# Row maxima of three batches turned by one narrow transpose and sent into the query operand by small transfers

**Profiler page.** How to read it: one execution, slowest core, us unless ns; L and a number is a source line. 1 busy time by engine, 2 the same in 40 slices (tenths; PEclk the granted TensorE clock), 3 DMA queues, 4 the chain that set the end, 5 groups by cost and what they waited for, 6 DMA issues and landing times.

```text
span 290.3 us, 5462 instructions
## 1 busy us (share of the span) xinstructions
PE 276.7 (95%) x1703; PEld 183.5 (63%) x1703; DVE 212.1 (73%) x433; ACT 164.2 (57%) x241; POOL 193.6 (67%) x221
## 2 busy tenths in 40 slices
PE   7999999888999999999999999999999999999994
PEld 2699995566877777787777777775333333433342
DVE  2988898769777778767767786665777888885233
ACT  2659999245433333343333333336999779879861
POOL 3267997588766766798577866435758888888200
PEclk9689999799999999999999999999999999999999
DMA  7999899675554444426444455311799999999923
GB/s 214 390 400 373 294 301 402 238 241 162 181 170 157 145 144 148 145 75 217 136 146 149 126 174 144 111 72 47 254 286 284 171 225 188 159 229 180 178 87 145
DMA packets 27702, 57.25 MB, mean 197 GB/s; under 512 B 3095, under 2 KB 3224, under 8 KB 27420
## 3 DMA queue, kind: packets, MB, share of 16 engines
q1 hardware_dynamic: 19408, 37.49, 35.6%
q0 software_dynamic: 7728, 18.62, 30.7%
q10 hardware_dynamic: 540, 0.80, 0.8%
HBM read 38.29 MB, written 18.61 MB: 196 GB/s over the span
## 4 chain that ended last, share of the span: by engine, by line
PE 80%; DVE 9%; DMA 3%; ACT 3%; issue 3%; ACTq 1%; POOL 0%; POOLq 0%
PE ps_l L1372 37%; PE ps_o L1292 8%; PE ps_l L1261 7%; PE ps_l L1350 6%; PE ps_l L1188 6%; PE ps_r L1237 3%; PE ps_r L1213 3%; PE ps_l L1172 2%; DMA w_split<-in_L_ffn_b_gate_dram 2%; ACT probs L782 2%; DVE row_max L1013 2%; PE ps_r L1225 2%; DMA row_in<-xn_rows,gather_i 1%; DVE hot_row L972 1%; PE ps_r L1226 1%
## 5 line engine op out<-in xcount | busy, mean ns | idle before, releaser
L1372 PE MATMUL ps_l<-w_split,t_hi 128*128 x312 | 100.1, 402 | 1.3 <-ACT t_hi L743 1.1
L1013 DVE TENSOR_REDUCE row_max<-ps_r 128x1 f32<-128x512 f32 x112 | 73.1, 683 | 9.9 <-PE ps_r L1237 9.7
L609 POOL TENSOR_TENSOR row_mid<-row_mid,bias_o 128x512 f32<-128x512 f32 x39 | 51.5, 1322 | 37.0 <-ACT row_mid L748 37.0
L748 ACT ACTIVATE row_mid<-row_mid 128x512 f32<-128x512 f32 x39 | 24.7, 633 | 84.5 <-DVE row_mid L1039 84.5
L782 ACT ACTIVATE probs<-ps_l 128x1024 f32<-128x1024 f32 (+1 forms) x63 | 62.2, 1017 | 10.9 <-PE ps_l L1261 10.4
L1372 PEld LDWEIGHTS ps_l<-w_split,t_hi 128*128 128x128 f32 x312 | 55.8, 188 | 11.8 <-issue 2.0
L1372 PE MATMUL ps_l<-w_split,t_lo 128*128 x156 | 61.3, 393 | 0.0
L643 POOL DMA_INDIRECT acc<-expert_rows,slots_i x32 | 49.7, 1552 | 14.7 <-issue 8.7
L1039 DVE TENSOR_TENSOR row_mid<-ps_l,bias_e 128x512 f32<-128x512 f32 x39 | 27.0, 691 | 30.9 <-PE ps_l L1372 30.8
L584 POOL DMA_INDIRECT row_in<-xn_rows,gather_i x39 | 40.9, 1049 | 9.1 <-issue 3.7
L1372 PEld LDWEIGHTS ps_l<-w_split,t_lo 128*128 128x128 f32 x156 | 29.3, 188 | 6.5
(11 more groups left out here) (213 smaller groups left out, 411.3 us busy)
## 6 DMA issues: line engine op xcount, KB each, us to landing
expert_rows<-row_mid SPq DMA_DIRECT2D x39, 256.0 KB, 2.0
xn_rows<-row_mid SPq DMA_DIRECT2D x16, 256.0 KB, 4.4
w_split<-in_L_ffn_W_e_dram SPq DMA_DIRECT2D x8, 512.0 KB, 5.2
w_split<-in_L_ffn_W_e_dram SPq DMA_DIRECT2D x4, 1024.0 KB, 11.0
acc<-in_L_attn_x_dram SPq DMA_DIRECT2D x16, 256.0 KB, 6.3
out_dram<-res SPq DMA_DIRECT2D x16, 256.0 KB, 4.2
row_in<-in_L_attn_x_dram SPq DMA_DIRECT2D x8, 256.0 KB, 5.9
w_split<-in_L_attn_x_dram SPq DMA_DIRECT2D x8, 256.0 KB, 7.1
```

The source lines that it names most:

```text
L609: pool.tensor_tensor(row_mid[:, n % 4, :], row_mid[:, n % 4, :], bias_o[:], ALU.add).then_inc(y_done, 1)
L1013: dve.tensor_reduce(row_max[:, b % 2, h, i:i + 1], ring_bank(item), AX.X, ALU.max).then_inc(freed_by_dve, 1)
L1372: mm = pe.matmul(ps_y[:, n % 2, :], a[:, n % 2, ks], rhs, start=(k == 0), stop=(k == 3 * KC - 1))
```

**Timings so far.**

- time, median of 3 (lowest to highest): 291.58 us (291.37 to 291.58)
- profiled execution, its own time and span: 292.08 us, 290.3 us
- granted TensorE clock, mean: 0.981
- TensorE busy (matmul): 276.7 us, 95%
- VectorE, ScalarE, GpSimd busy: 212.1, 164.2, 193.6 us
- chain that ended last, share of TensorE: 80%
- transposes of L1213 (k, q and max jobs): 96, in groups of four
- ScalarE copy of 128 x 512 into q_t (L771), median: 592 ns
- SyncE issue of eight loads of acc, 207.85 us on: 4.24 us
- acc load of 256 KB, issue to landing, median: 6.3 us
- indirect add into acc, issue to landing, median: 6.3 us

**Computes.**

```python
def attn(x):                       # x: layer-normed, (4, 512, 512); 8 heads of 8 values each
    qk = (x @ Wqk_w.T + Wqk_b).reshape(b, n, 8, 8, 2)
    q, k = qk[..., 0], qk[..., 1]  # per head
    v = (x @ Wv_w.T + Wv_b).reshape(b, n, 8, 8)
    scores = einsum('bhqd,bhkd->bhqk', q, k)
    attn = softmax(scores, axis=-1) / sqrt(64)
    out = einsum('bhsl,bhlv->bhsv', attn, v)
    return out @ Wo_w.T + Wo_b

def ffn(x):                        # 8 experts of 512 x 512, the best 2 of each token
    top_idx = top_k(x @ W_gate + b_gate, 2)
    y_all = relu(einsum('bsd,edh->bseh', x, W_e) + b_e)
    return mean(take_along_axis(y_all, top_idx), axis=2)

out = x + attn(layernorm(x)) + ffn(layernorm(x))
```

**Patch.** Of batches 0 to 2, VectorE writes the maxima into a narrow tile `max_cols` (128 x 32 for a group) and TensorE turns it by one transpose into 32 x 128. ScalarE copies that into `max_rows`, and eight transfers on the SyncE queue, of four rows of 128 values each, put it into `q_t`. Logits wait for `max_moved`. Batch 3 keeps the old way. On the SyncE queue these moves stand between the stores of expert rows, the loads of `acc` and the output stores. GpSimd's layout of q no longer waits for a max job. VectorE makes two late low halves ahead of the expert tiles and one in each of the next tiles, where before the first tiles had one or two. The semaphores of the two adds into `acc` are merged into one for each tile.

```diff
@@ tiles and order
+BY_ROWS = [(b, g) for b in range(B - 1) for g in range(G)]
...
+        max_rows = sb("max_rows", [2 * QT * HG, G, P], F32R)
...
+        max_cols = sb("max_cols", [P, G, 2, QT, HG], F32)
...
+        def wait_moved(eng, b, g):
+
+            eng.wait_ge(max_moved, 16 * 2 * QT * (G * b + g + 1))
@@ SyncE
+            def move_max(b, g):
+
+                if (b, g) != (0, 0):
+                    sp.wait_ge(max_moved, 16 * 2 * QT * (G * b + g))
+                wait_kept(sp, ("max", b, g))
+                for s in range(2):
+                    for i in range(QT):
+                        rows = slice((s * QT + i) * HG, (s * QT + i + 1) * HG)
+                        sp.dma_start(q_t[b][s:P:32, g, i * P:(i + 1) * P].bitcast(F32), max_rows[rows, g, :].bitcast(F32)).then_inc(max_moved, 16)
+
+            MOVES_AT = {15: (0, 0), 23: (0, 1), 31: (1, 0)}
             for n in range(NS):
                 sp.wait_ge(y_done, n + 1)
                 sp.dma_start(y_dram[n * P:(n + 1) * P, :], row_mid[:, n % 4, :]).then_inc(y_out[n % 4], 16)
+                if n in MOVES_AT:
+                    move_max(*MOVES_AT[n])
...
             sp.wait_ge(y_made, NS)
+            for i in range(QT):
+                load_acc(i)
+            move_max(1, 1)
+            for i in range(QT, NT):
+                load_acc(i)
+            move_max(2, 0)
             for i in range(NT):
-                load_acc(i)
-            for i in range(NT):
+                if i == QT:
+                    move_max(2, 1)
                 store(i)
@@ GpSimd
                 if n == 26:
-                    wait_filled(pool, ("max", 0, 1))
+                    wait_filled(pool, ("q", 0, 1))
                     lay_out(pool, pool_step, steps, 2, "q")
...
-            wait_filled(pool, ("max", 1, 1))
+            wait_filled(pool, ("q", 1, 1))
             lay_out(pool, pool_step, steps, 3, "q")
@@ ScalarE
-                elif kind in ("q", "max"):
+                elif kind == "q" or kind == "max" and (b, g) not in BY_ROWS:
                     dst = q_t[b][:, g, :]
+                elif kind == "max":
+                    if b >= 1:
+                        wait_moved(act, b - 1, g)
+                    act.activation(max_rows[:, g, :], ring_bank(job)[0:2 * QT * HG, 0:P], ACT.Copy).then_inc(freed_by_act, 1)
+                    return
@@ VectorE
+            for c in range(NW, NW + 2):
+                late_low(c)
             dve.wait_ge(experts_known, 1)
...
                 wait_kept(dve, group_scores[b, g][-1])
-                dve.wait_ge(q_laid[b], 1)
                 mx = row_max[:, b % 2, HG * g:HG * (g + 1), :].rearrange("p h i -> p i h")
...
+                if (b, g) in BY_ROWS:
+                    if b >= 1:
+                        wait_filled(dve, ("max", b - 1, g))
+                    high, rest = max_cols[:, g, 0], max_cols[:, g, 1]
+                else:
+                    dve.wait_ge(q_laid[b], 1)
...
             for n in range(NS + 1):
                 if n < NS:
                     rows_low(n)
-                if n < 3:
-                    late_low(NW + n)
+                if n == 0:
+                    late_low(NW + 2)
@@ TensorE
-                if kind in ("k", "q", "max"):
+                if (b, g) in BY_ROWS and kind == "max":
+                    pe.wait_ge(max_laid, 2 * b + g + 1)
+                    mm = pe.transpose(bank[0:2 * QT * HG, 0:P], max_cols[:, g].rearrange("p s i j -> p (s i j)"), ident[:])
+                elif kind in ("k", "q", "max"):
...
                 if kt == 0 and half == 0:
-                    wait_kept(pe, ("max", b, g))
+                    if (b, g) in BY_ROWS:
+                        wait_moved(pe, b, g)
+                    else:
+                        wait_kept(pe, ("max", b, g))
```

More of the change, by code:

```diff
@@ L73, in attention_and_experts @@
         ident = sb("ident", [P, P], F32)
-        before = sb("before", [P, P], BF16)
         ones = sb("ones", [P, P], BF16)
-        ramp = sb("ramp", [P, P], F32)
-        lower = sb("lower", [P, NE, NE], F32)
+        const_era = ExitStack()
+        before = sb("before", [P, P], BF16, const_era)
+        ramp = sb("ramp", [P, P], F32, const_era)
+        lower = sb("lower", [P, NE, NE], F32, const_era)
+        const_era.close()
+        max_rows = sb("max_rows", [2 * QT * HG, G, P], F32R)
         eps_t = sb("eps_t", [P, 1], F32)
@@ L96, in attention_and_experts @@
         v_second_0 = sb("v_second_0", [P, QT, HG, 2 * VC], F32)
-        sb("chosen_gap", [P, 2 * NT * 8 + 4 * 6 + NT * 2 + 8 * NT - (1 + QT) * HG * 2 * VC], F32)
+        max_cols = sb("max_cols", [P, G, 2, QT, HG], F32)
+        sb("chosen_gap", [P, 2 * NT * 8 + 4 * 6 + NT * 2 + 8 * NT - (1 + QT) * HG * 2 * VC - 2 * H * QT], F32)
         row_max = sb("row_max", [P, 2, H, QT], F32)
@@ L229, in attention_and_experts @@
         max_laid = sem("max_laid")
+        max_moved = sem("max_moved")
         logits_ready = sem("logits_ready")
@@ L236, in attention_and_experts @@
         acc_in = [sem(f"acc_in{i}") for i in range(NT)]
-        ya_in = [sem(f"ya_in{i}") for i in range(NT)]
-        yb_in = [sem(f"yb_in{i}") for i in range(NT)]
+        y_added = [sem(f"y_added{i}") for i in range(NT)]
         y_relu = sem("y_relu")
@@ L638, in _, with add_rows @@
                 pool.wait_ge(y_out[s], 16 * ((NS - s + 3) // 4))
-            def add_rows(i, r, before_it, landed):
-                pool.wait_ge(before_it[i], 16)
+            def add_rows(i, r):
+                if r == 0:
+                    pool.wait_ge(acc_in[i], 16)
+                else:
+                    pool.wait_ge(y_added[i], 16)
                 pool.indirect_dma_start(acc[:, i, :], None, y_dram,
                                         bass.IndirectOffsetOnAxis(ap=slots_i[:, r, i:i + 1], axis=0),
-                                        compute_op=ALU.add).then_inc(landed[i], 16)
+                                        compute_op=ALU.add).then_inc(y_added[i], 16)
             for i in range(NT + 2):
@@ L650, in _ @@
                 if i < NT:
-                    add_rows(i, 0, acc_in, ya_in)
+                    add_rows(i, 0)
                 if i >= 2:
-                    add_rows(i - 2, 1, ya_in, yb_in)
+                    add_rows(i - 2, 1)
         @block.scalar
@@ L1017, in lay_max @@
                 wait_kept(dve, group_scores[b, g][-1])
-                dve.wait_ge(q_laid[b], 1)
                 mx = row_max[:, b % 2, HG * g:HG * (g + 1), :].rearrange("p h i -> p i h")
[L1020 to L1023, removed]
+                if (b, g) in BY_ROWS:
[4 more added lines that the diff above has]
+                    dve.wait_ge(q_laid[b], 1)
+                    heads = lay[Q_LAY[b]][:].rearrange("p i (h c) -> p i h c", c=32)[:, :, HG * g:HG * (g + 1), :]
+                    high, rest = heads[:, :, :, 0], heads[:, :, :, 1]
+                link(dve.tensor_scalar(high.bitcast(F32R), mx, -1.0, None, ALU.mult))
+                dve.scalar_tensor_tensor(out=rest, in0=mx, scalar=-1.0, in1=high, op0=ALU.mult, op1=ALU.subtract).then_inc(max_laid, 1)
             for n in range(NS + 1):
@@ L1092, in result @@
                 job = ("out", b, i)
-                dve.wait_ge(yb_in[n], 16)
+                dve.wait_ge(y_added[n], 32)
                 if n >= 4:
@@ L1241, in first_logits @@
                 rows = slice(32 * job[2], 32 * job[2] + 32)
-                wait_kept(pe, ("max", 0, 0))
+                wait_moved(pe, 0, 0)
                 wait_bank(pe, job)
@@ L1297, in last_rows @@
             def last_rows(part):
-                pe.wait_ge(yb_in[NT - 1], 16)
+                pe.wait_ge(y_added[NT - 1], 32)
                 pe.wait_ge(exp_done, 2 * LAST - 1)
```

**Effect.** Change in run time: -0.6%.

| | before | after |
|---|---|---|
| time, median of 5 runs each (lowest to highest) | 291.42 us (291.37 to 291.58) | 289.62 us (288.92 to 290.20) |
| ratio, 95% interval | | 0.994 (0.9924 to 0.9957) |
| profiled execution, its own time and span | 292.08 us, 290.3 us | 289.80 us, 288.0 us |
| granted TensorE clock, mean | 0.981 | 0.987 |
| TensorE busy (matmul) | 276.7 us | 273.8 us |

The change makes the kernel 1.80 us, 0.6%, faster. The forecast was 289.3 us.

A forecast was written before the change was run, and what follows sets the result against it. TensorE was taken to bound the kernel where the change acts; six max jobs at 0.39 us each give 2.3 us, the low halves and moves nothing, so 291.6 - 2.3 = 289.3 us, range 288.0 to 291.0 us.

The forecast's parts named there:

- 2.3 us from the transposes: Six of the eight max jobs lose three of four transposes each: 6 x 0.39 = 2.3 us, half in tiles, half in units.
- TensorE bounds the expert tiles: Between the expert tiles TensorE is busy 25.00 of 25.00 us, so time taken out comes off the end nearly in full.
- What a transpose costs: In the max jobs, each further transpose costs (0.66 - 0.27) / 3 = 0.13 us, so three cost 0.39 us.
- Half of the gain in the attention units: Half of the 2.3 us from removed transposes comes in the units, where TensorE is busy 14.41 and 14.47 of 15.00 us.
- the smaller copy: ScalarE's copy at the max jobs shrinks from 128 x 512 to 32 x 128, helping only in the units; no size given.
- The low halves fit into idle time and give nothing: Two low halves, about 1.2 to 1.5 us each, fit VectorE's 3.44 us wait ahead of the first tile; no gain taken.
- TensorE ran the first tiles without waits on VectorE: At the low halves, TensorE already had no waits on VectorE, a reason for taking no gain there.
- The moves lie off the path: The eight small transfers per job have at least eight tiles or four units before the logits need them, so cost nothing.
- 10.5 us for a move: 4.24 us to issue eight transfers and 6.3 us to landing; the tightest, batch 2's second group, has about 11 us.
- strongest way to the other side: With DMA queues full in the units, the tightest move lands some 5 us late, TensorE waits at batch 2's fifth unit: 294.3 us.
- 6.3 us from issue to landing: Landing time assumed for the small transfers of a move, added to 4.24 us of issue for eight.
- GpSimd's earlier layout and the later loads of acc: Loads of acc slip by one move; GpSimd's later adds absorb it, helped by batch 3's q layout not awaiting a max job.

**Why the prediction was right in its total and wrong in its parts.**

**What the gain is made of.** The kernel went from 291.42 to 289.62 us, and the cause is double. The larger part is the way of the row maxima (six "max jobs", each of which brings one group's row maxima into the query operand): with it alone, the old order of VectorE's late low halves put back, the kernel took 290.51 us against 291.50 us, 1.0 us less. The rest is VectorE's order of these low halves of expert weights: alone it gave 290.88 us against 291.50 us, 0.6 us, with an interval from 0.1 to 1.3 us. The forecast was 2.3 us from the transposes and nothing from the low halves; the total of 289.3 us came within 0.3 us of the measured one by luck, since errors to both sides cancelled. In the trace the parts can be read as lead, that is by how much the same VectorE instruction starts earlier than in the kernel before: 0.82 us in the first expert tiles, 0.90 us at the three max jobs between tiles, 0.39 us at the three in the attention units, and 0.52 us lost again to a late transfer.

**TensorE bounds the expert tiles: held.** It was busy for 25.00 of 25.00 us there, before and after. The time taken out came off the end: each of the three max jobs between tiles moved everything behind it forward by 0.28 to 0.32 us, and with three unneeded narrow transposes put back these steps vanished and the kernel took 290.52 us, 0.90 us more than without them.

**What a transpose costs: mis-sized.** The prediction took (0.66 - 0.27) / 3 = 0.13 us for each further transpose, 0.39 us a job. The steps show 0.30 us a job on average, 0.10 us each. In the group of 0.66 us the first transpose itself lasts 0.33 us, as in all nine such groups in the attention units; the others follow 0.11 us apart, and between the expert tiles, where the time was gained, four take 0.60 us, which gives 0.11 us for a further one. The Trainium skill, "TensorE: Matmul & The Clock Gate", Part 4 (PE-mode transpose), has about 275 ns for a transpose of 128 x 128 bf16 in a kernel's context; the duration here, 273 ns in fp32, agrees, but it is not what removing one is worth.

**Half of the gain in the attention units: wrong.** The fourth and fifth max jobs, which lie in units, gave 0.02 us together. At the fourth, the chain after runs through a VectorE row maximum of 0.70 us directly ahead of the transpose, as it did before: TensorE had room there. At the fifth no such wait stands ahead of the transpose, and why the time did not come off there is not shown. At both, ScalarE's next exponential started 0.32 us sooner, and then ScalarE waited 0.33 and 0.24 us for TensorE. The sixth gave 0.37 us, but by ScalarE's copy, which fell from 0.59 to 0.25 us: with four narrow transposes the step stayed (0.35 us), with the copy made twice it fell to 0.06 us. The prediction had named the smaller copy as a help in the units, without a price. A share of 14.4 us in 15.0 us busy was read as "TensorE sets the time"; where TensorE and ScalarE hand each unit to each other, it does not say which of the two does at a given job.

**The low halves fit into idle time and give nothing: wrong in its second half.** They did fit: 2.34 us for two from 56.03 us, where VectorE had been idle for 3.44 us. But the claim that TensorE ran the first tiles without waits on VectorE was false. Ahead of the fourth tile it waited 1.06 us, which the profile put down to ScalarE, while VectorE's low half of that tile had begun late, behind late low halves of other experts that took 2.57 and 1.21 us, and ended 0.2 us before TensorE started. The 2.57 us are 1.2 us of work behind an addition of GpSimd (last section). With the new order that wait went in all six profiled executions that have it, and with the old order put back it was there again (1.0 us). What was left of it differs: in two of the six a wait of 0.3 to 0.5 us for a gathered row appeared in its place, and the lead rose by 0.8 us over the first tiles; in the other four, without such a wait, it rose by 1.15 to 1.46 us. With the old order it rose by 0.14 us. The windows that the prediction used began after this stretch.

**The moves lie off the path: wrong for one of six, and nearly for a second.** A move is the eight small transfers of one max job. The estimate was 10.5 us for a move against some 11 us until it is needed; both terms were 2 to 3 us too large, and the room between them was not there. The move of batch 2's second group took 8.5 us from ScalarE's copy to the landing: eight issues of about 0.5 us on SyncE's queue and 4.6 us for the last transfer. TensorE wanted it 8.1 us after the copy, and the lost lead was 0.52 us (0.29 to 0.74 us in the other executions with this move); with that group's maxima turned in the old way the loss was 0.00 us and the kernel took 289.10 us. So this one job gained 0.37 us and lost 0.52 us. The prediction's strongest way to the other side was that this move lands some 5 us late and TensorE waits for it: the mechanism was real, at a tenth of that size.

The prediction's 6.3 us from issue to landing, taken from the 256 KB loads of acc, held for no move. The last transfer landed 1.5 us after its issue at the first two moves between the tiles, 1.6 to 3.2 us after it at the third and fourth, 4.4 to 4.8 us at the sixth, and 14.2 to 15.3 us at the fifth, that of batch 2's first group. In the changed kernel the fifth landed at 235.82 us, and TensorE's logits that need it began 0.49 us later; with the old order of the low halves TensorE started 0.14 us after the landing, having stood idle for 0.06 us. The Trainium skill, "DMA: Bandwidth & Descriptors", Rules for kernel authors, says of many small transfers that under 64 KB one pays mostly overhead; these are of 2 KB, and the trace agrees, with 0.50 us of issue for each and 1.5 us to the landing even where the DMA engines were busy for 0.38 of the time (118 to 125 us). The 4.6 and 14.8 us were taken where they were busy all the time (shares 1.12 and 1.10); what held the fifth move for so much longer than the sixth is not shown.

**GpSimd's earlier layout and the later loads of acc: no effect seen.** The lead after changed by 0.02 us between 201 and 237 us.

**What to carry to other kernels.**

- Price a removed instruction by how far the group's end moves, not by its duration, and only where that engine is shown to run without gaps; where two engines take turns, look at each job in the chain for the one that releases the next.
- Before an engine is called unblocked, read its waits in the first rounds of a loop too, and look behind the named releaser for what ended last.
- Data that goes by small transfers needs its whole way counted, from the copy over each issue to the last landing, against the time of use in the faster kernel, not in the old one. The landing is to be taken from the stretch in which the transfer will run: for the same eight transfers it came 1.5 us after the last issue in one place and 14.8 us in another.

**What the runs showed of the hardware that was not expected.**

**The start of the kernel moves by up to 1.5 us, about half of it with TensorE's clock.** The profiled executions already led by 0.47 to 1.46 us at 42 us, ahead of every changed instruction; the kernel with the low halves alone, whose instructions up to there are those of the kernel before, led by 0.77 us. Windows of 12 to 20 us, before and then after (busy us and count of PE, PEld, DVE, ACT, POOL, then granted clock, DMA share, GB/s):

```profile
12.00:20.00 8.00, 8.00 (x50) 7.30 (x49) 7.08 (x21) 5.00 (x9) 4.74 (x18) 0.70 1.05 399
```

```profile
12.00:20.00 8.00, 7.51 (x54) 6.36 (x53) 7.72 (x23) 4.90 (x8) 4.67 (x17) 0.85 1.05 398
```

The mean granted clock is 0.70 and 0.85 there. In the timeline of before, matmuls of 208 columns start 0.21 us apart until 16.5 us and 0.11 us apart from 17.3 us on; after, the spacing is halved from 14.6 us on. That is the step from 1.2 to 2.4 GHz, about 2 us earlier. It was not the first one: the granted clock was 1.00 from 6.6 to 9.8 us before and from 7.7 to 11.0 us after, and 0.50 from there to the step. TensorE had been at work in both since 2.15 us, with no pause of more than 0.32 us, so what set the moment isn't shown. In all seven other executions the lead rises by the same 0.73 to 0.74 us between 16.9 and 19.3 us, where the execution of before had only just reached the upper level and the others had it since 15.6 us or earlier; this much fits the clock. The rest, from -0.31 to 0.66 us, was there by 13 us, and its cause is not shown. None of it favours the change: the times of before in the later measurements spread from 290.62 to 293.60 us, wider than what was to be measured, and the first five of 291.37 to 291.58 us made that spread look smaller than it is.

**VectorE's late low half waits for GpSimd's addition or subtraction.** Of the same shape, it took 1.21 to 1.25 us in most places, but 2.57 us in one place of before, 2.58 us in one of after, and 1.50 us at the first of before. GpSimd's timeline at the long one of before (which starts at 66.78 us), and then at the long one after (which starts at 60.12 us):

```profile
66.95 1.31 POOL L609 TENSOR_TENSOR row_mid<-row_mid,bias_o 128x512 f32<-128x512 f32 x1
```

```profile
59.22 2.38 POOL L570 TENSOR_TENSOR w_split<-w_split 128x1024 fp32r<-128x1024 f32 x1
```

GpSimd ends at 68.26 and 61.60 us; VectorE ends at 69.35 and 62.70 us, 1.1 us later in both cases, about the time of a whole low half. So VectorE got nothing done while GpSimd ran. The low half of 1.50 us is the same case: it ended at 62.34 us, 1.1 us after a GpSimd subtraction that ended at 61.24 us. In all eight profiled executions 27 late low halves met such a GpSimd instruction that was running already, or began within 0.2 us of their start, and each ended 1.08 to 1.14 us after it. Where GpSimd's addition came 0.8 us into a low half, the low half took its 1.21 us and the addition took 1.5 us in place of 1.3 us. The Trainium skill, "SBUF — State Buffer", SBUF: two separate sides, has the rule: the two engines share a port pair as an exclusive lock, taken by the one that starts first for a whole instruction, and a VectorE operation with two SBUF inputs is one that needs it against a GpSimd operation that reads SBUF. The trace agrees in these places, except that by its times GpSimd won at 66.95 us although VectorE's instruction shows a start 0.17 us earlier. No run here took GpSimd's addition away. It fits with the gain of one late low half per tile: two in a tile give two chances of meeting GpSimd while the tile's own low half queues behind them.
